# Adjacency row sums on TensorE two pieces at a time, with a lead of four pieces, in a four-layer graph kernel

## What was changed

The sums go in pairs: when the next piece may be summed, the one after it is summed too. The condition on the first of the two is tightened from `used + 5` to `used + 4`, so that the second is again at most `used + 5`. `LEAD` also stands in the condition that places `read_sums`.

```diff
-LEAD = 5
+LEAD = 4
...
             while used < SUMMED:
                 ahead = LEAD if used in STREAMED_AS else 0
                 if added == PIECES * (read + 1) and (used == added - 1 or used + ahead >= added or used == SUMMED - PER_X):
                     read_sums(read)
                     read += 1
                 elif added < SUMMED and added <= used + ahead:
-                    sum_piece(*divmod(added, PIECES))
-                    added += 1
+                    for n in (added, added + 1):
+                        sum_piece(*divmod(n, PIECES))
+                    added += 2
                 else:
                     used_piece(*divmod(used, PIECES))
                     used += 1
```

## What the kernel has to compute

```python
def _lap_mul(A, x):
    d = 1.0 / jnp.sqrt(jnp.sum(A, axis=-1))
    return d[:, None] * (A @ (d[:, None] * x))

z = leaky_relu(_lap_mul(A, x) @ W1 + b1)     # "smooth": row sums, then the product
S = top-4 of exp(-distance(z, z) / 2)
x = layernorm(x + _lap_mul(S + A, x) @ W2 + b2)
# three more layers that multiply by A follow
```

## Where the time went without the edit

| what | value |
|---|---|
| median of 3 runs | 1855.48 us (1854.14 to 1857.69) |
| the profiled execution's own time | 1858.93 us |
| its span in the profile | 1857.1 us |
| TensorE matmul busy, whole span | 1633.2 us (88%) |
| VectorE, ScalarE busy | 1391.9 us (75%), 975.2 us (53%) |
| row-sum matmuls (L1245) | 87.2 us busy, 32.9 us idle before them, 31.4 of it released by DMA |
| 120 to 160 us: TensorE busy, granted clock, DMA share | 34.69 of 40 us, 0.87, 0.75 |
| 126 to 130 us: the same | 1.93 of 4 us, 0.51, 1.01 |
| 160 to 200 us: the same | 40.00 of 40 us, 1.00, 0.70 |
| 232 to 236 us: the same | 2.23 of 4 us, 1.00, 0.66 |

### Profiler output for the unedited kernel

How to read it: one execution, slowest core, us unless ns; L and a number is a source line. 1 busy time by engine, 2 the same in 40 slices (tenths; PEclk the granted TensorE clock), 3 DMA queues, 4 the chain that set the end, 5 groups by cost and what they waited for, 6 DMA issues and landing times.

```text
span 1857.1 us, 21306 instructions
## 1 busy us (share of the span) xinstructions
PE 1633.2 (88%) x7456; PEld 1191.7 (64%) x7456; DVE 1391.9 (75%) x1351; ACT 975.2 (53%) x719; POOL 250.9 (14%) x226
## 2 busy tenths in 40 slices
PE   5789989798889859687778999999998999999996
PEld 0246667586667647566657888877755665677775
DVE  0237567679999998687768776799964877879887
ACT  0225465444444437454436775777745566656663
POOL 0000000000000006888870000000000000000110
PEclk8789999999999879898899999999999999999999
DMA  9977777500000008796686997999776678588892
GB/s 388 375 267 262 270 275 259 221 1 12 11 11 11 23 15 346 269 369 234 260 303 250 365 355 268 365 342 345 257 255 229 239 261 286 187 317 334 346 357 105
DMA packets 72535, 447.92 MB, mean 241 GB/s; under 512 B 9632, under 2 KB 14624, under 8 KB 21792
## 3 DMA queue, kind: packets, MB, share of 16 engines
q1 hardware_dynamic: 57024, 415.26, 59.7%
q10 hardware_dynamic: 11360, 23.53, 3.4%
q0 software_dynamic: 4096, 8.40, 1.4%
HBM read 436.67 MB, written 10.49 MB: 241 GB/s over the span
## 4 chain that ended last, share of the span: by engine, by line
PE 40%; DVE 23%; issue 12%; POOL 11%; ACT 4%; DMA 2%; DVEq 0%; ACTq 0%; POOLq 0%; SPq 0%; PEld 0%
PE ps L1127 17%; POOL gathered L389 9%; PE ps L1135 8%; DVE top_v L1018 8%; PE ps L1151 4%; DVE top_i L1020 4%; DVE low L706 4%; PE ps L1091 4%; PE ps L1156 2%; ACT high L426 2%; DVE low L698 1%; PE ps L1245 1%; DVE t L725 1%; DMA xr<-x_after 1%; PE ps L1061 1%
## 5 line engine op out<-in xcount | busy, mean ns | idle before, releaser
L706 DVE TENSOR_TENSOR low<-raw,high 128x2048 fp32r<-128x2048 f32 x304 | 691.4, 2310 | 174.2 <-ACT high L426 114.8
L426 ACT ACTIVATE high<-raw 128x2048 fp32r<-128x2048 f32 x304 | 570.2, 1909 | 112.7 <-PE ps L1135 98.2
L1127 PE MATMUL ps<-high,xh 128*128 128x512 f32 x1280 | 411.1, 403 | 16.8 <-ACT high L426 13.6
L1127 PE MATMUL ps<-high,xl 128*128 128x512 f32 x1280 | 400.1, 394 | 0.0
L1135 PE MATMUL ps<-low,xh 128*128 128x512 f32 x1280 | 350.9, 396 | 54.2 <-DVE low L706 54.0
L1135 PEld LDWEIGHTS ps<-low,xh 128*128 128x128 f32 x1280 | 239.3, 189 | 121.3 <-DVE low L706 69.5
L1127 PEld LDWEIGHTS ps<-high,xh 128*128 128x128 f32 x1280 | 236.9, 191 | 110.2 <-issue 51.3
L1127 PEld LDWEIGHTS ps<-high,xl 128*128 128x128 f32 x1280 | 243.6, 190 | 52.8
L698 DVE TENSOR_TENSOR low<-raw,high 128x2048 fp32r<-128x2048 f32 x64 | 144.4, 2287 | 106.8 <-ACT high L435 92.4
L389 POOL DMA_INDIRECT gathered<-scaled_rows,ids x128 | 190.2, 1486 | 51.3 <-issue 38.9
L643 ACT ACTIVATE scores<-ps 128x1024 f32<-128x1024 f32 x128 | 122.2, 1027 | 124.9 <-DVE top_i L1020 101.8
(11 more groups left out here) (182 smaller groups left out, 1407.8 us busy)
## 6 DMA issues: line engine op xcount, KB each, us to landing
raw<-at SPq DMA_DIRECT2D x396, 1024.0 KB, 5.1
xr<-x_in ACTq DMA_DIRECT2D x12, 512.0 KB, 7.3
x_after<-t ACTq DMA_DIRECT2D x12, 512.0 KB, 6.1
xr<-x_after ACTq DMA_DIRECT2D x12, 512.0 KB, 6.0
scaled_rows<-t ACTq DMA_DIRECT2D x4, 512.0 KB, 3.2
gathered<-scaled_rows,ids POOLq DMA_INDIRECT x128, 6.0
out<-t ACTq DMA_DIRECT2D x4, 512.0 KB, 4.5
w_sb<-w ACTq DMA_DIRECT2D x6, 64.0 KB, 10.0
```

Of the source, the lines that this page charges most:

```text
L426: act.activation(high[:, q % HI], raw[:, slot_of(s, q)], ACT.Copy).then_inc(hi_ready, 1)
L706: TT(low[:, slot], raw[:, slot], high[:, q % HI].bitcast(F32), ALU.subtract).then_inc(lo_ready, 1)
L1127: mm(acc(p, i * BANK, BANK), x_part[:, at_tile + j, :], chunk(high[:, q % HI, j], i), start=(q, j) == (0, 0) and x_part is xh[b], stop=False)
```

## On the chip

New time over old: 1.0041, so close to no change.

The changed kernel takes 1865.26 us (median of 8 runs, 1860.40 to 1868.37) against 1856.76 us before (8 runs, 1854.14 to 1858.98): ratio 1.0041, 95% interval 1.0030 to 1.0051. It is slower by 5.6 to 9.5 us. The profiled execution took 1867.75 us, its span is 1865.9 us, 8.8 us over that of before. The median of before was 1855.48 us when the forecast was made, from 3 runs; with 8 runs it is 1.3 us higher.

What follows compares the result with a forecast made beforehand. The change acts only in the first 240 us, with TensorE the bound from 138 us on; pairs and uncovered chain add 1.1 us and one slow product 1.5 us, giving 1858.0 us, range 1852.0 to 1863.5 us.

Steps and rivals of the forecast that it cites:

- A pair of sums is 0.39 us cheaper than two lone sums: On TensorE in the first 240 us, a pair of row sums costs 2.09 us, 0.39 us less than two lone ones.
- The forecast of the other side: Stalls make later waits vanish, only 17 cheaper pairs remain: 6.6 us, about 1849 us; chance of over 0.2% faster 0.11.
- The chain of 4.66 us: From readout end to the product using it, 4.66 us covered only by a pair of sums, in the last panel nothing.
- Pairs and chain together: Panels 1 to 3, without products: 8.7 to 8.8, 13.6 to 13.0 and 15.6 to 17.2 us, together +1.1 us.
- The longer idle can halve the clock: Longer TensorE idle can halve its clock for a while, as DMA waits at 126 to 134 us did; 1.5 us counted.
- The stalls let VectorE, ScalarE and the DMA queue run ahead: Strongest way to the other side: later waits vanish, leaving only the cheaper pairs, 6.6 us, about 1849 us.

## Review

### Why the prediction was wrong

The main cause of the measured 0.41%: the constant that the change lowers from 5 to 4 also places the readout, the step that turns a panel's sums into what the next products need. With 4 each readout is issued directly before the product that needs its result. What a product used to cover is now a wait of TensorE, 2.80, 2.80 and 4.66 us in the last three of the four panels against 1.77 us in all before, and the clock of TensorE falls in or behind these waits. With the readouts put back alone, and the sums still in pairs, the kernel took 1850.90 us, ratio 0.9967 to before; with the readouts moved alone, on the old kernel with single sums, 1868.08 us, ratio 1.0056. So the pairs are worth about -0.33% and the place of the readout more than takes that back.

Product n below is the product of piece n, numbered from 0; products 28, 44 and 60 are the first that need the result of a readout. All stretches come from one trace of each kernel.

- *A pair of sums is 0.39 us cheaper than two lone sums.* Near: 0.36 us in the timeline after, and 6.1 us in all by the ratio when only the pairs are changed. The forecast of the other side, that only the pairs remain, counted 17 of them; the timelines have 14 between products, and one more sum is hidden in a stretch bound by DMA. That its 6.6 us came near the measured 6.1 is partly luck: too many pairs stood in for the hidden sum.
- *The chain of 4.66 us through VectorE and ScalarE, from the readout to the product, is covered by nothing but a pair, and in the last panel by nothing.* Right: the waits stand there in the changed kernel, with the chain unchanged (6.49 us from the start of the readout, 6.50 before).
- *Pairs and chain together come to +1.1 us.* Somewhat short. With the idle time filled by matmuls of no use, which keep the clock up and shorten nothing, products 24 to 64 took 1.8 us longer than before. The trace of before has product 24 at half the clock, which the change has no part in; without this 1.0 us it is 2.8 us: 8.61 us for the uncovered chain less 5.86 us for the pairs, where the forecast's terms, split the same way, are about 7.9 and 6.7.
- *The longer idle can halve the clock, 1.5 us for one slow product.* This is the term that failed. It counted one slow product for three waits. Behind all three waits the granted clock was 0.50 to 0.66 in some stretch of 4 us: product 28 took 4.44 us, product 44 4.35 us, and in the last panel products 60 and 61 took 8.42 us together. With the waits filled the same products took 2.85, 2.85 and 5.57 us, so the low clock cost them 1.6, 1.5 and 2.9 us (2.4 of it in product 60 alone). The whole stretch was 6.2 us shorter, four times what was counted: 1.5 us is right for each of the first two waits, too little for the third, and was counted once. With 6.2 in place of 1.5 the sum would have been 7.3 us, near the measured 8.5 us between the medians (5.6 to 9.5 by the interval).
- *The stalls let VectorE, ScalarE and the DMA queue run ahead, so that later waits vanish.* Did not happen: from product 64 to the first score matmul the time is 121.88 us before and 121.95 us after, and the sums' waits for DMA did not shrink (31.4 us before, 33.8 after).

The forecast of 1858.0 us also started from a median of before of 1855.48 us (3 runs); 8 runs gave 1856.76, so 1.3 us of the 7.3 us that it fell short are not the change's. The only wait behind a readout in the stretch that the change acts on was 1.77 us before, and it had left the clock at 1.00, though waits for DMA of 1.42 to 2.09 us between sums at 122 to 131 us had gone with a granted clock of 0.51 in 126 to 130 us. In the changed kernel it fell while readout and wait stood side by side (granted 0.63 in 236 to 240 us). Why the clock falls behind one wait and not behind another stays open.

The Trainium skill says this of a wait that recurs: in "TensorE: Matmul & The Clock Gate", section "HAM oscillation — how this bites in real kernels", the DMA waits between the blocks of matmuls of one kernel, of about 3 to 5 us there, make each next block start at the lower clock. The trace agrees for the wait of 4.66 us (granted 0.50 in 240 to 244 us). The two waits of 2.80 us are shorter than those. Behind the one before product 44 the clock was low all the same (granted 0.57 in 172 to 176 us); behind the one before product 28, in the old kernel with the later readouts, the product ran at full clock.

Left open: by its ratio the kernel with the idle time filled is 0.05% faster than the kernel before (interval -0.15% to +0.06%), by the stretch of its trace 1.8 us (0.1%) slower. Its one trace is also 5.4 us shorter than that of before from product 64 to the end, and so are those of the other two kernels of that series by about 4 us, in work that no edit touches; this was not followed up. So of the 8.5 us that the filling gave back, the traces explain 6.2.

### What to carry to other kernels

A constant that bounds how far one loop runs ahead may also place something else; look up each use, and ask for each what stood between producer and consumer and what will stand there. Put the small, latency-bound step (here the readout) as early as its inputs allow, and do the batching around it: pairs with the old readout were 0.33% faster, pairs with the late one 0.41% slower. Price a new wait of TensorE as the wait plus the products behind it at half the clock, and count those products wait by wait: here 10.3 us of waits brought 6.2 us of slow products in the changed kernel, and the same three waits 3.3 us in the old kernel with its readouts moved.

### What the runs showed of the hardware that was not expected

The same wait need not lower the clock each time. With 2.80 us of waiting behind a readout and a pair of sums, product 28 started at full clock and slowed in its course in the changed kernel, and ran at 1.00 throughout in the kernel with single sums and the readouts one product later; product 44, behind the same 2.80 us, started at half the clock in both. Here are two stretches of the changed kernel and, in the next fence, two of the kernel with single sums:

```profile
104.00:108.00 4.00, 1.46 (x5) 1.22 (x6) 2.79 (x3) 3.03 (x3) 0.00 (x0) 0.91 0.10 41
108.00:112.00 4.00, 4.00 (x13) 3.11 (x13) 4.00 (x3) 0.00 (x0) 0.00 (x0) 0.66 0.00 0
```

```profile
104.00:108.00 4.00, 2.36 (x10) 1.98 (x11) 3.64 (x3) 2.13 (x2) 0.00 (x0) 1.00 0.01 6
108.00:112.00 4.00, 4.00 (x22) 2.35 (x22) 3.13 (x2) 0.00 (x0) 0.00 (x0) 1.00 0.58 190
```

The two stretches of the changed kernel show that the clock can fall after the wait is over, with TensorE busy for all 4 us (granted 0.66 in 108 to 112 us, after 0.91). And matmuls whose result nobody reads can pay: 41 of them, some 10 us of added busy time in stretches that were idle anyway, gave back about 8.5 us by the ratios, 6.2 us of it in the traced stretch of products 24 to 64.
